# State kept by groups of four heads, a third bank for the scores, and masked copies of q made by ScalarE

**Profile.** One profiled execution on the slowest core, in us unless ns is written; L12 is line 12 of the kernel. 1 busy time (PEld: TensorE's weight loads), 2 busy tenths in 40 slices (PEclk: granted clock), 3 DMA queues, 4 the chain that ended last, 5 costly groups with the idle time before them and its releaser, 6 DMA issues.

```text
span 917.3 us, 22134 instructions
## 1 busy us (share of the span) xinstructions
PE 793.7 (87%) x8130; PEld 499.2 (54%) x8130; DVE 707.5 (77%) x1817; ACT 433.9 (47%) x929; POOL 502.2 (55%) x666
## 2 busy tenths in 40 slices
PE   3787888794989898989989998989898989889895
PEld 1655665572555565545555555555555545555553
DVE  1488888876597877788888888787877788888785
ACT  3388888833344343434443434444443444443441
POOL 4146667555356564647464655556564546473642
PEclk9799999995899997999999999999997999999998
DMA  9212223212001010101101010101010101000000
GB/s 271 70 50 80 70 74 93 75 51 69 1 14 36 13 37 13 36 13 36 28 21 48 9 40 13 35 13 36 13 37 12 36 13 36 22 26 25 2 14 12
DMA packets 42203, 36.49 MB, mean 40 GB/s; under 512 B 1744, under 2 KB 34544, under 8 KB 42096
## 3 DMA queue, kind: packets, MB, share of 16 engines
q1 hardware_dynamic: 40320, 29.37, 11.4%
q10 hardware_dynamic: 1776, 5.70, 2.0%
HBM read 22.48 MB, written 12.58 MB: 38 GB/s over the span
## 4 chain that ended last, share of the span: by engine, by line
PE 59%; POOL 13%; issue 9%; DVE 9%; ACT 8%; DMA 0%; POOLq 0%; DVEq 0%; ACTq 0%
PE bank L1236 11%; PE bank L1139 10%; POOL t L1468 6%; PE bank L1113 6%; PE bank L1184 5%; PE bank L1164 4%; PE bank L1178 4%; POOL pat L1444 3%; PE bank L1151 2%; DVE acc L1663 2%; DVE ms L1547 2%; PE bank L1194 2%; PE bank L1244 2%; ACT kTm L708 2%; DVE pT L869 2%
## 5 line engine op out<-in xcount | busy, mean ns | idle before, releaser
L1444 POOL TENSOR_SCALAR_AFFINE_SELECT pat<-pat 128x512 f32<-128x512 f32 x256 | 219.7, 884 | 233.6 <-ACT pat L1358 228.1
L1358 ACT ACTIVATE pat<-bank 128x512 f32<-128x512 f32 x256 | 138.9, 593 | 176.0 <-PE bank L1139 173.5
L1663 DVE SCALAR_TENSOR_TENSOR acc<-bank,w,acc 128x128 f32<-128x128 f32 x448 | 156.9, 350 | 27.8 <-PE bank L1236 14.1
L1236 PE MATMUL bank<-mexp,y1T 128*128 128x512 f32 x256 | 158.4, 704 | 8.3 <-DVE acc L1663 8.3
L1139 PE MATMUL bank<-qm,b_kT 32*32 32x512 f32 (+3 forms) x2048 | 145.4, 447 | 13.7 <-ACT pat L1358 12.0
L1236 PEld LDWEIGHTS bank<-mexp,y1T 128*128 128x128 f32 x256 | 43.3, 206 | 73.9 <-issue 42.7
L1376 ACT ACTIVATE zT<-bank 128x128 f32<-128x128 f32 x64 | 17.8, 278 | 131.4 <-PE bank L1184 131.4
L1178 PEld LDWEIGHTS bank<-fqT,state 128*128 128x128 f32 x480 | 64.4, 199 | 28.0 <-issue 27.9
L1184 PE MATMUL bank<-pat,vm 128*32 128x128 f32 x2048 | 70.0, 278 | 0.0
L1164 PEld LDWEIGHTS bank<-qkv,fk 128*128 128x128 f32 x480 | 61.6, 200 | 7.7 <-issue 7.7
L1164 PE MATMUL bank<-qkv,fk 128*128 128x128 f32 x480 | 64.3, 283 | 0.0
(11 more groups left out here) (147 smaller groups left out, 1513.5 us busy)
## 6 DMA issues: line engine op xcount, KB each, us to landing
xs<-x_dram SPq DMA_DIRECT2D x16, 256.0 KB
xn_scratch<-xn SPq DMA_DIRECT2D x16, 256.0 KB
y_scratch<-y SPq DMA_DIRECT2D x16, 256.0 KB
b_xs<-x_dram SPq DMA_DIRECT2D x16, 256.0 KB, 3.3
b_xn<-xn_scratch SPq DMA_DIRECT2D x16, 256.0 KB, 3.6
b_y<-y_scratch SPq DMA_DIRECT2D x16, 256.0 KB, 2.8
out_dram<-outs SPq DMA_DIRECT2D x16, 256.0 KB, 2.5
w1T<-w1T_dram ACTq DMA_DIRECT2D x4, 512.0 KB, 11.7
```

Of the source, the lines that this page charges most:

```text
L1236: nc.tensor.matmul(to[:], y1T[b.parity][:, c * P:(c + 1) * P], mexp[:, half * 512:(half + 1) * 512], start=True, stop=True)\
L1358: nc.scalar.activation(pat[c % 2][:, g * GA:(g + 1) * GA, :].rearrange("p j q -> p (j q)"), S_BANKS[k][:], ACT.Square, scale=1.0 / DA).the ...
L1444: nc.gpsimd.affine_select(out=heads, in_=heads, compare_op=ALU.is_ge, fill=zero, base=0, pattern=[[0, GA], [1, P]], channel_multiplier=-1) ...
L1663: nc.vector.scalar_tensor_tensor(out=acc[e % 2][:, c, :], in0=src[:, k * D:(k + 1) * D], scalar=w[b.parity][:, c, e:e + 1], in1=prior, op0 ...
```

**Timings so far.**

| what | before |
|---|---|
| time, median of 3 runs | 922.21 us (921.58 to 922.53) |
| profiled execution: its time / its span | 919.14 us / 917.3 us |
| mean granted TensorE clock | 0.931 |
| PE busy | 793.7 us (87%), 8130 matmuls |
| DVE busy | 707.5 us (77%) |
| POOL busy | 502.2 us (55%) |
| ACT busy | 433.9 us (47%) |
| chain that ended last, by engine | PE 59%, POOL 13%, issue 9%, DVE 9%, ACT 8% |

**Task.**

```python
xn = _layernorm(x)

# branch 1: HA = 16 heads of DA = 8, S = 512
q, k, v = split(xn @ Wq.T + bq), split(xn @ Wk.T + bk), split(xn @ Wv.T + bv)
q = _apply_rope(_rmsnorm(q, norm_w), cos, sin)
k = _apply_rope(_rmsnorm(k, norm_w), cos, sin)
scores = einsum('bqhd,bkhd->bhqk', q, k)
pattern = square(scores / 8) * causal
z = einsum('bhqk,bkhd->bqhd', pattern, v).reshape(B, S, 128)
attn = xn + z @ Wo.T

# branch 2: softmax attention (4 heads), norm, then 8 experts by the largest gate, capacity 1024
y1 = _ln(xn + _mha(xn)); y2 = _ln(y1 + _moe(y1))

out = x + attn + y2
```

**Change tried.** Features are grouped by four heads: 4 x 40 = 160 features and 32 value columns for each group. The first 128 features of a group are one matmul of 32 columns, the last 32 of the four groups share one 32-column slot at four partition offsets; state, its mask (`headw`, built once) and the value product follow. The state takes one bank, and the freed one becomes a third bank for the scores, used in rotation. ScalarE writes the four masked copies of q from PSUM, where it wrote one copy that VectorE multiplied four times.

```diff
-    state = [sb(f"state{i}", [P, FB, D]) for i in two]
+    state = [sb(f"state{i}", [P, OFF, 32]) for i in two]
...
-    S_BANKS, G_BANKS, ST_A, ST_B, B_Z = bank[0:2], bank[2:5], bank[5], bank[6], bank[7]
+    S_BANKS, G_BANKS, B_ST, B_Z = (bank[0], bank[1], bank[6]), bank[2:5], bank[5], bank[7]
...
 def pe_scores
-            if n >= 2:
-                pe.wait_ge(s["pat"].sem, s["pat"].by(b, n - 1))
+            if n >= 3:
+                pe.wait_ge(s["pat"].sem, s["pat"].by(b, n - 2))
             else:
-                pe.wait_ge(s["pat"].sem, s["pat"].by(b.prev()))
+                pe.wait_ge(s["pat"].sem, s["pat"].by(b.prev(), HA - 2 + n))
...
-            to = S_BANKS[k][:].rearrange("p (j q) -> p j q", j=GA)
+            to = S_BANKS[(HA * b.number + n) % 3][:].rearrange("p (j q) -> p j q", j=GA)
...
 def pe_fq
+        src = fq[(c + 1) % 2][:].rearrange("p h o i -> p (h o i)").rearrange("p (g f) -> p g f", g=GA)
...
-            last = nc.tensor.transpose(to[:, k % 4 * P:(k % 4 + 1) * P], fq[(c + 1) % 2][:].rearrange("p h o i -> p (h o i)")[:, k * P:(k + 1) * P], ident[:])
+            if k < GA:
+                last = nc.tensor.transpose(to[:, k * P:(k + 1) * P], src[:, k, 0:P], ident[:])
+            else:
+                for g in range(GA):
+                    last = nc.tensor.matmul(to[32 * g:32 * g + 32, 0:P], src[:, g, P:FG], ident[:], start=True, stop=True)
...
 def pe_state
-        for k in range(FB):
-            to = ST_A[:, k * P:(k + 1) * P] if k < 4 else ST_B[:, 0:P]
-            last = nc.tensor.matmul(to, fk[c % 2][:].rearrange("p h o i -> p (h o i)")[:, k * P:(k + 1) * P],
-                                    qkv[b.parity][:, c, 2 * D:3 * D], start=(c == 0 and k in (0, 4)), stop=(c == TT - 2),
+        src = fk[c % 2][:].rearrange("p h o i -> p (h o i)")
+        for g in range(GA):
+            nc.tensor.matmul(B_ST[:, 32 * g:32 * g + 32], src[:, FG * g:FG * g + P], qkv[b.parity][:, c, 2 * D + 32 * g:2 * D + 32 * g + 32],
+                             start=(c == 0 and g == 0), stop=(c == TT - 2), skip_group_check=True)
+        for g in range(GA):
+            last = nc.tensor.matmul(B_ST[32 * g:32 * g + 32, P:FG], src[:, FG * g + P:FG * (g + 1)],
+                                    qkv[b.parity][:, c, 2 * D + 32 * g:2 * D + 32 * g + 32], start=False, stop=(c == TT - 2),
                                     skip_group_check=True)
...
 def pe_values
-            for k in range(FB):
-                nc.tensor.matmul(B_Z[:, 0:P], state[(c - 1) % 2][:, k, :], fqT[(c + 1) % 2][:, k, :], start=(k == 0), stop=False,
+            by_head, turned = state[(c - 1) % 2], fqT[(c + 1) % 2]
+            for g in range(GA):
+                nc.tensor.matmul(B_Z[32 * g:32 * g + 32, 0:P], by_head[:, g, :], turned[:, g, :], start=True, stop=False,
                                  skip_group_check=True)
+            for g in range(GA):
+                r = slice(32 * g, 32 * g + 32)
+                nc.tensor.matmul(B_Z[r, 0:P], by_head[r, GA, :], turned[r, GA, :], start=False, stop=False, skip_group_check=True)
...
-    def act_qT(b, turn):
+    def act_qm(b, turn):
         act.wait_ge(passed, turn.full)
-        act.wait_ge(s["qm"].sem, s["qm"].by(b.prev()))
-        nc.scalar.activation(qT[:], turn.to[:], ACT.Copy).then_inc(s["qT"].sem, 1)
+        act.wait_ge(s["s_full"].sem, s["s_full"].by(b.prev().prev()))
+        for j in range(GA):
+            nc.scalar.activation(qm[b.parity][:, j, :], turn.to[:], ACT.Copy, scale=jmask[:, j:j + 1]).then_inc(s["qm"].sem, 1)
...
-    def dve_qm(b):
-        dve.wait_ge(s["qT"].sem, s["qT"].by(b))
-        dve.wait_ge(s["pat"].sem, s["pat"].by(b.prev().prev()))
-        for j in range(GA):
-            nc.vector.tensor_scalar(qm[b.parity][:, j, :], qT[:], jmask[:, j:j + 1], None, ALU.mult).then_inc(s["qm"].sem, 1)
...
 def dve_state
-        nc.vector.tensor_tensor(state[c % 2][:, 0:4, :], ST_A[:].rearrange("p (k d) -> p k d", k=4), featw[:, 0:4, :], ALU.mult)\
+        nc.vector.tensor_tensor(state[c % 2][:], B_ST[:, 0:FG].rearrange("p (k d) -> p k d", k=OFF), headw[:], ALU.mult)\
             .then_inc(s["state"].sem, 1)
-        nc.vector.tensor_tensor(state[c % 2][:, 4, :], ST_B[:, 0:P], featw[:, 4, :], ALU.mult).then_inc(s["state"].sem, 1)
```

More of the change, by code:

```diff
@@ L24 @@
 FB = HA * OFF * DA // P
+FG = GA * OFF * DA
 E, FF = 8, 512
@@ L139, in build @@
         featw = loaded["featw"]
+        headw = sb("headw", [P, OFF, 32])
         jmask = loaded["jmask"]
@@ L288, in _ @@
         squared.act_double(b0)
-        squared.act_qT(b0, T("q'"))
+        squared.act_qm(b0, T("q'"))
         squared.act_kT(b0, T("k'"))
@@ L373, in _ @@
         squared.dve_ms(b0)
-        squared.dve_zero_scores()
+        squared.dve_zero_scores((0, 1))
         prep.tables_in(dve)
@@ L377, in _ @@
         soft.gain(s14, dve)
+        squared.dve_zero_scores((2,))
         squared.dve_qn(b0)
@@ L383, in _ @@
         squared.dve_rope(b0)
-        squared.dve_qm(b0)
         soft.front_free(dve)
@@ L489, in dve_tables @@
             nc.vector.tensor_copy(b1pad[:, e, :, e::E], b1T[:, e].unsqueeze(2).broadcast_to([P, FC, TT])).then_inc(b1pad_ready, 1)
+        featw, headw = m["featw"], m["headw"]
+        nc.vector.tensor_copy(headw[:, 0:GA, :], featw[:, 0, 0:32].unsqueeze(1).broadcast_to([P, GA, 32])).then_inc(rope_ready, 1)
+        for g in range(GA):
+            r = slice(32 * g, 32 * g + 32)
+            nc.vector.tensor_copy(headw[r, GA, :], featw[r, g + 1, r]).then_inc(rope_ready, 1)
         for c in range(TT):
@@ L508, in tables_in @@
     def tables_in(eng):
-        eng.wait_ge(rope_ready, 3 * TT)
+        eng.wait_ge(rope_ready, 3 * TT + 1 + GA)
         eng.wait_ge(m_read, E)
@@ L947, in squared_attention_and_experts @@
 def squared_attention_and_experts(nc, t, bank, m):
-    ident, wqkvT, woT, mexp, cpad, wg, bqkv, ln, rope, featw, jmask = (
-        m[k] for k in ("ident", "wqkvT", "woT", "mexp", "cpad", "wg", "bqkv", "ln", "rope", "featw", "jmask"))
+    ident, wqkvT, woT, mexp, cpad, wg, bqkv, ln, rope, headw, jmask = (
+        m[k] for k in ("ident", "wqkvT", "woT", "mexp", "cpad", "wg", "bqkv", "ln", "rope", "headw", "jmask"))
     upper, ones, first, mhalf, lneps, eps, carry = (m[k] for k in ("upper", "ones", "first", "mhalf", "lneps", "eps", "carry"))
@@ L976, in squared_attention_and_experts @@
     outs = [sb(f"outs{i}", [P, TT, D]) for i in two]
+    second_qd = sb("qd1", [P, TT, H2, DA + OFF - 1])
     sq = sb("sq", [P, TT, H2, DA])
@@ L982, in squared_attention_and_experts @@
     qr = sb("qr", [P, TT, 2 * D])
-    qT = sb("b_qT", [P, TT * P])
     qm = [sb(f"qm{i}", [P, GA, TT * P]) for i in two]
-    qd = [sb(f"qd{i}", [P, TT, H2, DA + OFF - 1]) for i in two]
+    qd = [sb("qd0", [P, TT, H2, DA + OFF - 1]), second_qd]
     vm = [sb(f"vm{i}", [P, TT, HA, 32]) for i in two]
@@ L1023, in squared_attention_and_experts @@
         xxn=1, res=1, xT=1, qkv=TT, vm=TT, sq=1, ms=1, lnv=1, r0=1,
-        va=1, ra=1, rb=1, rc=1, rr=1, qn=1, t1=TT, t2=2, qr=1, qd=2, qT=1, qm=GA, kT=1,
-        fk=TT - 1, fq=TT - 1, fqT=2 * (TT - 1), st_full=TT - 1, state=2 * (TT - 1),
+        va=1, ra=1, rb=1, rc=1, rr=1, qn=1, t1=TT, t2=2, qr=1, qd=2, qm=GA, kT=1,
+        fk=TT - 1, fq=TT - 1, fqT=2 * (TT - 1), st_full=TT - 1, state=TT - 1,
         s_full=HA, pat=HA, masked=HA, z_full=TT, z=TT, y1T=1, lg=1, top=1, sh=1, ge=1, gs=1, gr=1,
@@ L1035, in squared_attention_and_experts @@
     LAST = [n for n in TURNS if "'" not in n]
-    MOVED = {"xT'": ("xT", 1, 1), "q'": ("qT", 1, 1), "k'": ("kT", 1, 1), "y1T'": ("y1T", 1, 1), "lg'": ("lg", 1, 1),
+    MOVED = {"xT'": ("xT", 1, 1), "q'": ("qm", GA, 1), "k'": ("kT", 1, 1), "y1T'": ("y1T", 1, 1), "lg'": ("lg", 1, 1),
              "rank'": ("carry", 1, 1), "wT": ("wT", 1, 0), "bias": ("ym", 1, 0), "out": ("zo", 1, 0)}
@@ L1160, in pe_state @@
         else:
-            pe.wait_ge(s["state"].sem, s["state"].by(b, 2 * c))
-        for k in range(FB):
-            to = ST_A[:, k * P:(k + 1) * P] if k < 4 else ST_B[:, 0:P]
-            last = nc.tensor.matmul(to, fk[c % 2][:].rearrange("p h o i -> p (h o i)")[:, k * P:(k + 1) * P],
-                                    qkv[b.parity][:, c, 2 * D:3 * D], start=(c == 0 and k in (0, 4)), stop=(c == TT - 2),
+            pe.wait_ge(s["state"].sem, s["state"].by(b, c))
+        src = fk[c % 2][:].rearrange("p h o i -> p (h o i)")
[5 more added lines that the diff above has]
+                                    qkv[b.parity][:, c, 2 * D + 32 * g:2 * D + 32 * g + 32], start=False, stop=(c == TT - 2),
                                     skip_group_check=True)
@@ L1357, in act_square @@
                 act.wait_ge(s["z_full"].sem, s["z_full"].by(b.prev(), TT - 1 + c))
-            nc.scalar.activation(pat[c % 2][:, g * GA:(g + 1) * GA, :].rearrange("p j q -> p (j q)"), S_BANKS[k][:],
```

(21 more changed lines are left out.)

**Outcome.** The kernel needs nearly the same time, 0.5% more.

| | before | changed |
|---|---|---|
| median of 16 runs each | 922.34 us (921.01 to 927.32) | 931.88 us (923.95 to 950.48) |
| time at 1.2 GHz in the span, 2 x (1 - clock) x span | 127 us | 168 us |
| profiled execution: its time / its span | as shown above | 933.66 / 931.9 us |
| mean granted TensorE clock | as shown above | 0.910 |
| busy: PE, DVE, ACT | as shown above | 801.2, 661.7, 462.9 us |

The kernel became slower: the ratio is 1.005, 95% interval 1.0026 to 1.0075. The engines are PE (TensorE), DVE (VectorE), ACT (ScalarE) and POOL (GpSimd).

What follows compares the result with a forecast made beforehand. TensorE was taken to bound the second phase, a chain of back-to-back PE pieces; 2.0 us saved per block, times 15 to 16 blocks, made some 30 us, hence 893 us, range 878 to 911.

Steps and rivals of the forecast that it cites:

- The step that failed: State update: passes look paced by weight loads, so shorter rows buy nothing; eight plus eight narrow ones again 1.15 us.
- The way to slower that the forecast named: Block's end: longer idle before rotated q keeps PE's clock low, ACT copies delay k copy and scores; about 930 us; slower 0.07.
- The state part of the value product: Value product per query tile: ten passes of 1.19 us become sixteen small ones of about 0.4 us, 0.8 us saved.
- The feature transpose: Per query tile: one of five transposes, 0.14 us, becomes eight narrow passes, 0.25 us; 0.1 us lost.
- a wait of 0.8 us: Block's start, at the scores bank: the third bank removes PE's 0.8 us wait there.
- 2.0 us was forecast: Saving per block: 0.8 (bank) + 2 x 0.8 (values) - 2 x 0.1 - about 0.2 (tighter waits on DVE's experts).
- ScalarE's four masked copies: Copies of q on ACT: 4 x 0.58 us, ending just when the k copy starts for other reasons, so delaying nothing.
- The stretch between the last qkv product and rotated q: Block's end: time saved there only lengthens PE's wait for rotated q and k, a chain the change leaves alone.
- off the path: VectorE loses four products and two wide state multiplies a block, without effect on the critical path.

**Why the prediction was wrong.**

**The main cause: TensorE ran at 1.2 GHz for 41 us longer.** The forecast was 893 us, faster by some 30 us; the change made the kernel slower, by 0.5 to 1.0% (median 931.9 us against 922.3). In the profiled runs the time at the lower clock rose from 127 to 168 us. PE does about half as much in it, so 41 us more cost up to 20.5 us; the span grew by 14.6 us. So by this estimate about 6 us at most is what the shorter work brought. For a run of the changed kernel of 925.2 us (clock 0.914) the same sums give 32 us more at 1.2 GHz, a cost of up to 16 us, and a span 6.2 us longer, so about 10 us at most.

**Where the clock went.** The state update loads as many 128-column weights per pass as before, but streams 32 columns behind each where it streamed 128. In a block of the changed kernel the clock fell as this update began, and PE stayed at 1.2 GHz for 10.2 us in which it was busy throughout (77 matmuls). With the rows lengthened to 96 columns and nothing else changed, 10.2 us of the same block, from the feature transpose on, ran at the full clock (118 matmuls), and the kernel took 917.2 us, not told apart from the kernel before on that chip (918.3 us; ratio 0.9986, interval 0.9972 to 1.0001). With the rows of the kernel before cut to 32 columns, it lost 1.8% although it computed less. So the short rows in the state update are shown as a cause, from both sides.

They don't do it alone. With VectorE making the copies of q again and the short rows kept, the kernel took 916.9 us beside 918.7 for the kernel before; and in the changed kernel the clock fell behind the scores in blocks 1 to 5 only. What the short rows change is how often that happens and how long it lasts: with rows of 96 or 128 columns in none to three of the sixteen blocks of a profiled run, for 3.4 us each, with rows of 32 in one to fourteen, for 6.8 to 13.7 us each. Why one block has it and another doesn't stays open. The Trainium skill, "TensorE: Matmul & The Clock Gate", in its part on the HAM clock gate, says that how busy PE has lately been sets its clock. The trace agrees in part only: the clock fell behind a pause of 0.64 us, but then PE was held at 1.2 GHz while its records show it busy for 10.2 of 10.2 us, so busy time in a profile doesn't tell what the clock will be.

**The three parts don't add.** The state by groups alone cost 3.3%, ACT's copies alone 0.5%, both together 7.6%; with the third bank but without ACT's copies the kernel was 0.2% faster (interval 0.9955 to 1.0005, so not told apart from no change). The third bank shortens PE's pause in front of the short rows from 0.80 to 0.64 us and lets three groups of scores run together; ACT's copies add a pause of up to 0.94 us a little earlier. With the short rows, the clock fell behind the scores in 10 to 14 blocks of the runs with two scores banks (0.80 us) and in 1 to 5 of those with three (0.64 us). That pauses ahead of the short rows make the clock fall more often fits all the runs, but no run changed a pause alone, so it is not shown.

**The step that failed: short rows in the state update were put down as costing nothing.** The forecast said that passes are paced by loads, so that 32 columns would take as long as 128. The time at the full clock bears this out: 1.01 us for eight passes of 32 columns, 1.06 us for eight of 96. What it left out is that the same passes with shorter rows leave the clock at 1.2 GHz more often and for longer. The way to slower that the forecast named, the clock held down by a longer wait for rotated q, came in small part at most: that wait stayed at 1.8 us, and the stretches at 1.2 GHz around it add up to 61 us, against 55, where those behind the scores went from 7 to 44 us.

**The gains were over-sized as well.** The state part of the value product was to shrink from 1.19 to 0.4 us. At the full clock it took 1.11 us before (the 1.19 us hold some time at the lower clock), and now 0.71 us, because eight 32-column passes took 0.36 us and the eight 32 x 32 ones 0.35 us; so 0.40 us was saved in place of 0.8. The price had been taken from the rate of a long run of such passes, 32 in 1.01 us, or 0.25 for eight; by that rate, too, sixteen would take 0.5 us and not 0.4. The Trainium skill, "TensorEngine Tiling (Array Packing)", Key Properties, says that changing the tiling mode drains the engine; the extra 0.1 us for each short group agrees in direction, but no run isolates it. The feature transpose lost 0.24 us in place of 0.1 (0.79 us, against 0.55 us for five transposes at the same place before). The third bank was to remove a wait of 0.8 us; from the first scores to the transpose took 2.75 us in place of 3.24 us, so it brought 0.49 us, since the fourth group still waits for ScalarE's first square, which ends 0.64 us after the third group. The state update took 0.09 us longer (1.21 us against 1.12). Per block this makes 0.49 + 2 x 0.40 - 2 x 0.24 - 2 x 0.09 = 0.63 us, where 2.0 us was forecast. Over 16 blocks that is 10 us, near the 6 and 10 us that the two sums with the clock leave for it at most; the clock took more.

**ACT's copies were not free.** The forecast had ScalarE's four masked copies end just when its copy of k starts, and so delay nothing. They took 2.41 us and in the block looked at ended 0.5 us before the copy of k; but they also hold the PSUM bank that the block's last experts' product needs. PE waited up to 0.94 us for it in some early blocks; alone, the copies made the kernel 0.47% slower.

**What was right.** The stretch between the last qkv product and rotated q gave nothing back, as forecast: its value product got shorter by 0.40 us, but a new wait of 0.4 us for GpSimd's causal mask stands inside it, and PE still waits 1.8 us for q. VectorE, 46 us less busy, was off the path: PE's longest wait for one of its operations besides q, at an experts' bank, stayed at 0.8 us.

**What to carry to other kernels.**

Where TensorE is near its bound, a matmul that keeps its weight loads and streams fewer columns isn't a free reduction: compare the mean granted clock and the stretches at 1.2 GHz before and after, and where the clock falls, try the longer rows again, with the surplus columns going to unused PSUM, which here brought the ratio to the kernel before from 1.005 to 0.9986. Price a short group of small-tile matmuls by a short group in the trace, not by the rate of a long one. Parts of a change that act on the same clock don't add, so measure them in combination as well as alone.

**What the runs showed of the hardware.**

- PE without an idle gap was held at 1.2 GHz for 10.2 us, and the same order of work with rows of 96 columns in place of 32 in one group of passes ran all of it at 2.4 GHz.
- Behind the scores of a block the clock fell to 1.2 GHz with rows of 96 or 128 columns in 0 to 3 of 16 blocks, for 3.4 us each (three profiled runs), and with rows of 32 in 1 to 14, for 6.8 to 13.7 us each (five profiled runs).
- Eight passes with 128 x 128 weights took 1.01 us with 32 columns and 1.06 us with 96.
- Two changes that cost 3.3% and 0.5% alone cost 7.6% together, with the time at 1.2 GHz at 196, 131 and 262 us, against 127 us in the kernel before.
